# Group norm, query and key projection and values joined in one phase of each attention layer; Gaussian weights held on three tiles

## The edit

`norm_qkv` takes the place of `group_norm`, `project_split` and `values` in layers 1 and 3. The activations are loaded once, normalised in place, and stay on chip; TensorE then runs two projection chunks and one value tile in turn, over four accumulation buffers for chunks and two for values. All weights are loaded at the start. In layer 3 (`blocks=True`) the activations stay in image order; VectorE writes the projected chunks in block order, and GpSimd lays out the 128 tokens of a value tile one tile ahead. The loops are written out, where they were hardware loops with two bodies.

`group_weights` loads the queries in six pieces into a buffer that holds all of them, has three logit buffers in place of two, works on three tiles in each turn of its loop (maximum and shift of tile n+2, sum, reciprocal and product of tile n+1, split of tile n), and stores the output of the first image when it is complete.

The diff, cut to its core (`group_norm` also loses its block-order branch):

```diff
-def project_split(nc, tag, xn, w, scale, bias, parts, plain):
...
+def norm_qkv(nc, tag, xc, gmat, w, scale, bias, bias_v, parts, plain, v, nh, dh, blocks=False, eps=1e-5):
...
+        y = ph.sb("y", [128, 4, L])
+        p = [ph.sb(f"p{a}", [128, 4, L], BF16) for a in range(3)]
         rest = ph.sb("rest", [128, 2, SWP])
-        ps = [ph.psum(f"ps{r}", [128, SWP]) for r in range(2)]
-        s_aff, s_mm, s_y, s_p0, s_rest, s_p1, s_p2 = (
-            ph.sem(n) for n in "affine matmul y part0 rest part1 part2".split())
-        s_x = [ph.sem(f"x{t}") for t in range(CT)]
-        s_w = [ph.sem(f"w{r}") for r in range(2)]
-        s_stored = [[ph.sem(f"stored{r}{b}") for b in range(B)] for r in range(2)]
-        NB = B * NCP
-        JOBS = 2 * CT
-        w_v = w.rearrange("(t p) (j m) -> j p t m", p=128, m=128)
+        xs = ph.sb("xs", [128, 3, CT, 128])
+        vs = ph.sb("vs", [128, VR, C])
+        ps = [ph.psum(f"ps{r}", [128, SWP]) for r in range(4)]
+        pv = [ph.psum(f"pv{r}", [128, C]) for r in range(2)]
+        pg = ph.psum("pg", [128, 2, CT, B])
...
+                for t in range(CT):
+                    for b in range(B):
+                        sp.dma_start(x[:, t, b, :], xc_v[t, b]).then_inc(s_x[t][b], 16)
+                sp.dma_start(gm[:, :, :], gmat.rearrange("(t p) c -> p t c", p=128)).then_inc(s_gm, 16)
+                sp.dma_start(wt[:, :, :], w_v).then_inc(s_w, 16)
                 sp.dma_start(sc[:, :], scale).then_inc(s_aff, 16)
                 sp.dma_start(bi[:, :], bias).then_inc(s_aff, 16)
+                sp.dma_start(bv[:, :], bias_v.partition_broadcast(128)).then_inc(s_aff, 16)
+                for u in range(UNITS):
+                    j, b, r = u // B, u % B, u % 4
+                    sp.wait_ge(s_p2, NCP * (u + 1))
+                    sp.dma_start(plain_v[j // CT, j % CT, b], y[:, r, :]).then_inc(s_stored[r], 16)
+                    for a in range(3):
+                        sp.dma_start(parts_v[j // CT, j % CT, b, a], p[a][:, r, :]).then_inc(s_stored[r], 16)
+                    for n in range(NBX * u, NBX * (u + 1)):
+                        sp.wait_ge(s_vs, n + 1)
+                        sp.dma_start(v_v[n // QT, n % QT], vs[:, n % VR, :].rearrange("p (h d) -> p h d", d=dh))\
+                          .then_inc(s_vout[u % 2], 16)
...
+                def chunk(m):
+                    u, k = m // NCP, m % NCP
+                    j, b = u // B, u % B
+                    if m == 0 or m == NCP:
+                        pe.wait_ge(s_xn, CT * (b + 1))
+                    if m >= 4:
+                        pe.wait_ge(s_y, m - 3)
+                    for t in range(CT):
+                        last = pe.matmul(ps[m % 4][:, :], wt[:, t, j * 128:(j + 1) * 128], x[:, t, b, k * SWP:(k + 1) * SWP],
+                                         start=t == 0, stop=t == CT - 1)
+                    last.then_inc(s_mm, 1)
+                def value_tile(n):
+                    b, i = n // QT, n % QT
+                    if n >= 2:
+                        pe.wait_ge(s_vs, n - 1)
+                    if blocks:
+                        pe.wait_ge(s_xs, n + 1)
+                    for t in range(CT):
+                        tok = xs[:, n % 3, t, :] if blocks else x[:, t, b, i * 128:(i + 1) * 128]
+                        last = pe.matmul(pv[n % 2][:, :], tok, wt[:, t, 2 * C:3 * C], start=t == 0, stop=t == CT - 1)
+                    last.then_inc(s_vmm, 1)
+                for m in range(M):
+                    chunk(m)
+                    if m % 2:
+                        value_tile(m // 2)
...
+                for b in range(B):
+                    for t in range(CT):
+                        dve.tensor_scalar(x[:, t, b, :], x[:, t, b, :], mean[:, t, b:b + 1], rstd[:, t, b:b + 1],
+                                          ALU.subtract, ALU.mult).then_inc(s_xn, 1)
+                dve.wait_ge(s_aff, 48)
+                def plain_chunk(m):
+                    u, k = m // NCP, m % NCP
+                    j, r = u // B, u % 4
+                    if k == 0 and u >= 4:
+                        dve.wait_ge(s_stored[r], 64 * (u // 4))
+                    dve.wait_ge(s_mm, m + 1)
+                    dst, new = y[:, r, k * SWP:(k + 1) * SWP], ps[m % 4][:, :]
+                    if blocks:
+                        dst, new = rows_first(dst), new.rearrange("p (y b x) -> p y b x", b=NBX, y=BY)
+                    dve.tensor_scalar(dst, new, bi[:, j:j + 1], sc[:, j:j + 1], ALU.add, ALU.mult).then_inc(s_y, 1)
+                def rest_chunk(m):
+                    u, k = m // NCP, m % NCP
+                    r, part = u % 4, slice(k * SWP, (k + 1) * SWP)
+                    dve.wait_ge(s_p0, m + 1)
+                    if m >= 2:
+                        dve.wait_ge(s_p2, m - 1)
+                    dve.tensor_tensor(rest[:, m % 2, :], y[:, r, part], p[0][:, r, part], ALU.subtract).then_inc(s_rest, 1)
+                def value_tile(n):
+                    if n >= VR and n % NBX == 0:
+                        dve.wait_ge(s_vout[n // NBX % 2], 16 * NBX * (n // VR))
+                    dve.wait_ge(s_vmm, n + 1)
+                    dve.tensor_tensor(vs[:, n % VR, :], pv[n % 2][:, :], bv[:, :], ALU.add).then_inc(s_vs, 1)
+                plain_chunk(0)
+                for m in range(M):
+                    if m + 1 < M:
+                        plain_chunk(m + 1)
+                    rest_chunk(m)
+                    if m % 2:
+                        value_tile(m // 2)
...
+                for m in range(M):
+                    u, k = m // NCP, m % NCP
+                    r, part = u % 4, slice(k * SWP, (k + 1) * SWP)
+                    act.wait_ge(s_y, m + 1)
+                    act.activation(p[0][:, r, part], y[:, r, part], ACT.Copy).then_inc(s_p0, 1)
+                    act.wait_ge(s_rest, m + 1)
+                    act.activation(p[1][:, r, part], rest[:, m % 2, :], ACT.Copy).then_inc(s_p1, 1)
...
+                def lay_out(n):
+                    chunk, bx = block_tile(n)
+                    if n % QT == 0:
+                        pool.wait_ge(s_xn, CT * (n // QT + 1))
+                    if n >= 3:
+                        pool.wait_ge(s_vmm, n - 2)
+                    pool.tensor_copy(xs[:, n % 3, :, :].rearrange("p t (y x) -> p t y x", x=BX),
+                                     chunk.rearrange("p t (y b x) -> p b t y x", b=NBX, y=BY)[:, bx]).then_inc(s_xs, 1)
+                if blocks:
+                    lay_out(0)
+                for m in range(M):
+                    u, k = m // NCP, m % NCP
+                    r, part = u % 4, slice(k * SWP, (k + 1) * SWP)
+                    if blocks and m % 2 == 0 and m // 2 + 1 < NV:
+                        lay_out(m // 2 + 1)
+                    pool.wait_ge(s_p1, m + 1)
+                    pool.tensor_tensor(p[2][:, r, part], rest[:, m % 2, :], p[1][:, r, part],
+                                       ALU.subtract).then_inc(s_p2, 1)
         idn = ph.sb("idn", [128, 128])
-        qs = ph.sb("qs", [128, 2, CT, 128])
+        qs = ph.sb("qs", [128, CT, B, L])
         tv, mt, et, lt, st, dt, rt = (ph.sb(f"t{i}", [128, 1]) for i in range(7))
         small = ph.sb("small", [128, 1], mybir.dt.uint32)
         top = ph.sb("top", [128, 2, NH1])
         d = ph.sb("d", [128, 2, NH1, GP])
         e = ph.sb("e", [128, 2, NH1, GP])
-        s = ph.sb("s", [128, NH1])
-        r_s = ph.sb("r_s", [128, NH1])
+        s = ph.sb("s", [128, 2, NH1])
+        r_s = ph.sb("r_s", [128, 2, NH1])
         g = ph.sb("g", [128, 2, NH1, GP])
-        rest = ph.sb("rest", [HP, 2, 128])
+        rest = ph.sb("rest", [HP, 2, 2, 128])
         p = [ph.sb(f"p{a}", [HP, 2, T], BF16) for a in range(3)]
-        ps = [ph.psum(f"ps{r}", [128, NH1, GP]) for r in range(2)]
+        ps = [ph.psum(f"ps{r}", [128, NH1, GP]) for r in range(3)]
         pt = [ph.psum(f"pt{r}", [128, 2, 128]) for r in range(2)]
         (s_c, s_t, s_tlink, s_tact, s_log, s_top, s_d, s_e, s_s, s_rs, s_g, s_turn, s_p0, s_rest, s_p1, s_p2) = (
             ph.sem(n) for n in ("const t tlink tact logits top d exp sum rsum g turned part0 rest part1 "
                                 "part2").split())
-        s_q = [ph.sem(f"q{r}") for r in range(2)]
+        s_q = [ph.sem(f"q{i}") for i in range(B * CT)]
         s_out = ph.sem("out")
-        q_v = q.rearrange("(b c p) (t w) -> b t p c w", b=B, p=128, w=128)
-        out_v = parts.rearrange("a (b f p) n -> a f p b n", b=B, f=2)
+        q_v = q.rearrange("(b c p) (i n) -> b i p c n", b=B, p=128, i=CT)
+        out_v = parts.rearrange("a (b f p) n -> a f b p n", b=B, f=2)
         def at(a, n):
             return p[a][:, :, :].rearrange("p f (n w) -> p f n w", w=128)[:, :, n, :]
...
+                for b in range(B):
+                    for i in range(CT):
+                        part = slice(i * L // CT, (i + 1) * L // CT)
```

(188 more changed lines are left out.)

163 lines of the change are left out of this document (27 added, 136 removed).

## The program it belongs to

```python
# group norm: 32 groups of 12 channels, mean and variance over the image and the group
xn = (g - mean(g)) / sqrt(var(g) + 1e-5)
# layer 1 (12 heads of 32)
q, k, v = split(xn @ W_qkv, 3)
gw = softmax(einsum('bhnd,hmd->bhnm', q, gp) / softplus(t_param))     # 20 Gaussians per head
attn = softmax(q k^T * scale) * (gw gw^T), each row divided by its sum
x = x + (attn @ v) @ W_proj
# layer 3 (6 heads of 64)
q, k, v = split(xn @ qkv_w + qkv_b, 3)
attn = softmax(q k^T * scale + rel_h + rel_w)
x = x + (attn @ v) @ proj_w + proj_b
```

## The kernel as it stood

| what | value |
| --- | --- |
| time, median of 3 runs | 9440.01 us (9434.17 to 9443.45) |
| the profiled execution's own time | 9445.49 us |
| its span in the trace | 9443.6 us |
| TensorE busy over the span | 7616.2 us (81%) |
| VectorE busy | 6880.8 us (73%) |
| ScalarE busy | 4379.4 us (46%) |
| GpSimd busy | 1600.1 us (17%) |
| mean granted TensorE clock, as a share of full speed | 0.907 |

### One profiled run, no edit

One profiled execution on the slowest core, in us unless ns is written; L12 is line 12 of the kernel. 1 busy time (PEld: TensorE's weight loads), 2 busy tenths in 40 slices (PEclk: granted clock), 3 DMA queues, 4 the chain that ended last, 5 costly groups with the idle time before them and its releaser, 6 DMA issues. The chain is left out here.

```text
span 9443.6 us, 125480 instructions
## 1 busy us (share of the span) xinstructions
PE 7616.2 (81%) x39156; PEld 3431.1 (36%) x39156; DVE 6880.8 (73%) x13906; ACT 4379.4 (46%) x8904; POOL 1600.1 (17%) x1412
## 2 busy tenths in 40 slices
PE   4955777776766699999999999953487899999994
PEld 2522333333434133333333333321257344444442
DVE  3858999997344488888888888839643566666662
ACT  0264333333222588888888888811023232322330
POOL 0004777774221000000000000004034000000000
PEclk9968999999886599999999999976785899999996
DMA  4146666664253211011111111041353534444425
GB/s 164 46 163 198 193 195 193 195 192 152 89 236 83 69 31 26 22 30 31 31 31 31 31 31 31 4 185 45 136 206 92 99 77 92 78 81 81 84 44 184
DMA packets 427110, 939.83 MB, mean 100 GB/s; under 512 B 139933, under 2 KB 263829, under 8 KB 397656
## 3 DMA queue, kind: packets, MB, share of 16 engines
q1 hardware_dynamic: 421368, 925.86, 33.8%
q10 hardware_dynamic: 5184, 7.08, 0.2%
HBM read 680.00 MB, written 252.72 MB: 99 GB/s over the span
## 5 line engine op out<-in xcount | busy, mean ns | idle before, releaser
L2360 DVE TENSOR_REDUCE at_nmax<-at_ps 128x1 f32<-128x464 f32 (+1 forms) x2160 | 1372.2, 635 | 318.0 <-PE at_ps L2184 307.3
L2289 ACT ACTIVATE at_junk<-at_ps,at_nmax 128x464 bf16<-128x464 f32 (+1 forms) x2160 | 1393.4, 645 | 376.6 <-DVE at_nmax L2360 347.8
L2334 DVE SCALAR_TENSOR_TENSOR at_w<-at_ps,at_e 128x464 f32<-128x464 f32 (+1 forms) x2160 | 1354.2, 629 | 22.1 <-PE at_ps L2184 21.6
L2285 ACT ACTIVATE at_e<-at_ps 128x464 f32<-128x464 f32 (+1 forms) x2160 | 1180.1, 546 | 119.6 <-PE at_ps L2184 116.6
L2718 ACT ACTIVATE at_w<-at_ps 128x768 f32<-128x768 f32 x648 | 525.0, 810 | 1344.3 <-PE at_ps L2647 1344.2
L799 POOL TENSOR_TENSOR ss_read<-ss_state,ss_cb 128x768 f32<-128x768 f32 x576 | 1041.8, 1809 | 147.7 <-DVE ss_state L926 110.0
L2755 DVE TENSOR_REDUCE at_nmax<-at_ps 128x1 f32<-128x384 f32 x1296 | 682.0, 554 | 400.6 <-PE at_ps L2621 342.1
L871 ACT ACTIVATE ss_ps<-ss_dt,ss_a_rate 128x768 f32<-128x768 f32 x576 | 521.3, 905 | 917.5 <-DVE ss_state L926 911.9
L2184 PE MATMUL at_ps<-at_ka,at_qa 96*128 96x464 bf16 (+1 forms) x2160 | 808.2, 374 | 107.9 <-ACT at_junk L2289 57.5
L834 PE MATMUL ss_ps<-ss_read,ss_idn 128*128 128x512 f32 (+1 forms) x2304 | 840.1, 489 | 34.3 <-POOL ss_read L799 34.3
L926 DVE TENSOR_TENSOR_SCAN ss_state<-ss_ps,ss_carry,ss_drive 128x768 f32<-128x768 f32 x384 | 838.7, 2186 | 0.0
(11 more groups left out here) (214 smaller groups left out, 11236.1 us busy)
## 6 DMA issues: line engine op xcount, KB each, us to landing
ss_cb<-c_rows SPq DMA_DIRECT2D x1152, 192.0 KB, 3.4
split<-ps_p SPq DMA_DIRECT2D x72, 576.0 KB, 6.1
gn_x<-x SPq DMA_DIRECT2D x12, 2304.0 KB, 16.2
plain<-ps_y SPq DMA_DIRECT2D x24, 1152.0 KB, 4.2
at_rel<-rel_h SPq DMA_DIRECT2D x108, 216.0 KB
xn<-gn_x SPq DMA_DIRECT2D x9, 2304.0 KB, 9.6
at_xs<-split SPq DMA_DIRECT2D x36, 576.0 KB
at_xs<-split SPq DMA_DIRECT2D x36, 432.0 KB
```

The costliest lines, as they stand in the source:

```text
L2285: act.activation(e[:, (NC * (tb + k) + c) % EB, 0:chunks[c][1]], bank(SCORE_B, tb + k, c), ACT.Exp).then_inc(s_keys_exped, 1)
L2289: act.activation(junk[:, (NC * (ta + k) + c) % NA, 0:chunks[c][1]], bank(SCORE_A, ta + k, c), ACT.Exp, bias=nmax[:, ta + k, c:c + 1], accu ...
L2334: dve.scalar_tensor_tensor(w[:, t % WB, part(c)], bank(GATE, t, c), 1.0, e[:, (NC * t + c) % EB, 0:chunks[c][1]], ALU.mult, ALU.mult, accu ...
L2360: dve.tensor_reduce(nmax[:, ta + k, c:c + 1], bank(SCORE_A, ta + k, c), AX.X, ALU.max, negate=True).then_inc(s_max_taken, 1)
```

## Expected

Where the change acts, the kernel was taken as bound by a row of phases with loads at the head, stores and a barrier at the end; 9440 - 61 - 60 - 54 = 9265 us, range 9225 to 9315.

## On the chip

Change in run time: -2.3%.

The changed kernel takes 9225.7 us (median of 4 runs, 9208.45 to 9226.81); the kernel before took 9437.09 us (median of 4, 9432.74 to 9443.45) in the same comparison. The medians are 211.4 us apart; the ratio over all runs is 0.9773, 95% interval 0.9758 to 0.9787. I had forecast 9265 us, so 175 us less, with a range of 9225 to 9315: the direction held, and the time lies at the very bottom of the range. The profiled execution after took 9226.6 us, with a span of 9224.8 us.

A forecast was written before the change was run, and what follows sets the result against it.

The forecast's parts named there:

- 61, 60 and 54 us: Forecast gains: layer 1's joined phase 61 us, layer 3's joined phase 60 us, Gaussian phase 54 us.
- the idle heads of the phases: Layer 1: TensorE stands 46.3 and 29.9 us before chunks and values, chiefly for activations the phase before has just written.
- TensorE would set the pace: Joined phase, layer 1: TensorE's 217 us of work exceeds VectorE's some 94 plus about 20 and GpSimd's 66 plus layout.
- the splitting and layout would be hidden: Joined phase: VectorE and GpSimd have less work than TensorE; layer 3's 60 us gain assumes the layout hidden.
- layer 1's joined phase would end near 2855 us: Joined phase, layer 1: ends near 2855 us, where the next phase began at 2916.5; 61 us less.
- a normalising that I left at 2618.4: Joined phase, layer 1: everything up to normalising stays; TensorE can begin about 4 us after 2618.4.
- an estimated 15: Joined phase, layer 1: 15 us for the last split, the stores and the barrier.
- VectorE would be the limit at 2.6 us a tile: Gaussian phase: with three tiles in work VectorE limits, near 2.6 us a tile with gaps; 36 tiles take 94 us.
- an estimated 14: Gaussian phase: a head of 14 us, beside 94 us of tiles and an end of 14, 122 us in all.
- three tiles in work: Gaussian phase: tiles 2.15 us busy take 3.9, the rest waits; three in work give 122 us for 176, 54 less.
- small value stores behind large ones on one queue: Joined phase: stores hold the value buffers, 26 us a unit in place of 18, 9460 us; slower kernel given 0.03.

## Afterwards

### Why the direction was right and the size was not

The main cause of the measured outcome is waiting taken out, not work. In layers 1 and 3 the activations no longer make a trip through memory between phases, and TensorE's stand-still ahead of the chunk and value products fell from 46.3 + 29.9 us to 5.0 us in layer 1. In the Gaussian phase a tile goes through in 1.93 us in place of some 3.9, since VectorE has another tile to work on during the turn and the exponential. The joined phase gains 138.3 us in the two layers, the Gaussian phase 79.1 us; together they are the 217 us that the traces show, for a measured time of 211.4 us less. I had forecast 61, 60 and 54 us, so the parts were 42 us short.

- **That the idle heads of the phases carry the joined phase's gain: right, and half of it shown.** With nothing but the store and reload of the normalised activations put back, each layer's phase grew by 36.2 and 35.8 us, and the kernel took 9295.4 us. The rest is read from the traces, and no run put it back. In layer 1 the first product comes 44.4 us sooner: 35.2 us of that are the trip, 3.3 us the start, where VectorE began at 2587.64 and not 2590.97 (six load pieces in place of three), and some 6 us are left for the barrier and the second phase's own start. The 29.9 us before the value products, which had a phase of their own, are gone, and the products take 7.3 us less. Against this the end takes 12.1 us more. That is the 69.5 us found.
- **That TensorE would set the pace and the splitting and layout would be hidden: right.** Six chunks and three value tiles take 17.42 us, and 54 product instructions at the 0.322 us that the rows show take 17.4. But weaving values between chunks is not where the gain lies: with all values behind all chunks the products took 8.2 us longer, and the phase was still 3.5 and 3.3 us shorter, because less was left to store at its end (4.4 us from the last product to the next phase, against 16.6).
- **That layer 1's joined phase would end near 2855 us: 8.0 too late (2846.97).** The first product came at 2619.65, where I had put about 2622.4 (4 us into a normalising that I left at 2618.4, though the smaller load pieces brought it forward to 2615.25). The products took 210.7 us, where I had added the busy times of the two old phases, 217. Each of those had its own slow start, with products 0.64 us apart at a granted clock of 0.50 for 5.9 and 5.3 us; the joined phase has one, of 3.0 us. At half the pace that saves an estimated 4 us; the rest was not traced. The end took 16.6 us for an estimated 15. Layer 3 gained 8.8 us more than forecast, layer 1 8.5.
- **That VectorE would be the limit at 2.6 us a tile in the Gaussian phase "with its gaps", 94 us in all: this is the step that failed.** It was the largest error, 19.5 of the 42 us. The rows said 2.15 us busy a tile, and I added gaps between instructions. There are none to add where neighbours don't depend on each other: they overlap. Six instructions that are recorded with 2.24 us take 1.93 us from start to start. 36 x 1.93 is 69.5 us; from the first maximum (2856.64) to the last stores' issue (2931.13) were 74.5 us, for the 94. The head took 9.7 us for an estimated 14, and the end 12.9 for 14, which is another 5.4 us. With the instructions in the order of their dependence, and all else alike, a tile took 2.11 us and the phase 5.0 us more, so part of the pace is the new order itself.
- **That the gain of this phase comes from three tiles in work: right, and shown.** With the former order put back and all else left, the tile took 3.84 us, the phase 65.6 us more, and the kernel 9294.66 us. What remains, 13.5 us, belongs to the loads, the loop, the third logit buffer and the earlier store together; these were not taken apart.
- **That small value stores behind large ones on one queue might hold the loop: they did not.** A unit (six chunks and three value tiles) kept 17.42 us with the DMA engines 0.60 busy.

On the overlap, the Trainium skill says in "Perfetto Trace Analysis", section "Optimizing Scalar/DVE Operations", that half of an instruction's profiled overhead, the write acknowledgement, overlaps with the next instruction. The trace agrees: instructions recorded with 0.39 to 0.42 us start 0.30 to 0.34 us apart. Read first, the sentence would have warned against adding gaps to recorded durations.

VectorE alone does not set those 1.93 us, as I had supposed it would. TensorE takes as long: from 2870 to 2920 us, in the middle of the loop, it was busy with logits and turns for 48.7 of 50 us, at a granted clock of 0.50 (the 1.2 GHz level). From the timeline of the kernel after, the logits of one tile, and VectorE once no logits are left:

```profile
2901.80 1.41 PE L1750 MATMUL gw_ps<-gw_gp,gw_qs 128*128 128x80 f32 x6
...
2925.97 0.40 DVE L1813 TENSOR_TENSOR gw_g<-gw_e,gw_r_s 128x240 f32<-128x240 f32 x1
2926.28 0.40 DVE L1805 TENSOR_REDUCE gw_s<-gw_e 128x12 f32<-128x240 f32 x1
```

The logits end at 2903.21 and the maximum that reads them starts at 2903.24, 0.44 us after the product in front of it; at the end of the loop, with no logits to wait for, the product is followed after 0.31 us. So about 0.1 us of each tile is a wait for TensorE, and VectorE alone would take an estimated 1.8 us a tile (0.33 + 0.30 + 0.32 + 0.20 + 0.34 + 0.31). No run changed TensorE's share to test this.

### What to carry to other kernels

Where phases hand data over through memory, price the hand-over by the idle time of the engine that starts the next phase: here one trip of 7 MB out and back cost 36 us, and giving the data a place on chip brought all of it. Check what is left to store after the last product, since that is the phase's end: weaving the two loops made the products 8.2 us shorter and the end 12.2 us longer. When a chain over several engines is opened up by more tiles in work, take the pace of the new limit from the distance between starts of neighbouring independent instructions, not from recorded durations, and never with gaps added, and set beside it what each other engine needs for a tile at the clock it is granted there; then put instructions that don't need each other side by side.

### What the runs showed of the hardware that was not expected

- A VectorE instruction may start before the recorded end of the one in front. The sum over 128 x 240 elements, recorded with 0.39 us, was followed after 0.30 us by an instruction that did not need it and after 0.42 us by one that did.
- The same subtraction on VectorE (the remainder of a chunk, 128 x 384 float32) took 0.711 us on average in the chunk loop before, 0.576 us in the woven loop and 0.915 us with the values behind the chunks. It took 0.55 us where GpSimd was idle and 0.96 us where it began 0.37 us into a GpSimd subtraction of 0.91 us, as in this timeline of the kernel with the values last. The rows of the three traces show what sets it: of the instructions that began within the first 0.8 us of a GpSimd subtraction, 173 in all, each ended 0.40 to 0.43 us after that subtraction's end, however early it had begun. So most of its work waits until GpSimd is through. It set no pace here, and no run took GpSimd's part away.

```profile
2700.97 0.91 POOL L1569 TENSOR_TENSOR qk_p<-qk_rest,qk_p 128x384 bf16<-128x384 f32 x1 [1.05 <-ACT qk_p L1548]
2701.34 0.96 DVE L1521 TENSOR_TENSOR qk_rest<-qk_y,qk_p 128x384 f32<-128x384 f32 x1 [0.41 <-ACT qk_p L1546]
```

- In the selective scan, which the change does not touch, a scan instruction of VectorE is recorded with 2186 ns before and 1834 ns after, and the product ahead of it with 1307 and 958 ns. Yet VectorE's busy time up to 2582 us is 2065.8 us in both traces, and the next phase starts at 2582.13 and 2582.06 us. The instructions overlap, and only how much of the overlap is recorded as duration moved; in the four kernels of the experiments, with the same scan, it lies between (2070 to 2101 ns). A mean duration can move by a quarter with no change in the engine's busy time or in the stage's length.
